# State space loop: order of TensorE's work in a step, lag of the additions, and which states ScalarE scales

### What is the reference?

```python
def _L1_attn_ref(x, W_in, conv_w, conv_b, W_delta, b_delta, W_B, W_C, W_out, A_log, D):
    xp = x @ W_in
    x_gate, x_in = jnp.split(xp, 2, axis=-1)
    x_in = jax.nn.silu(x_gate) * x_in
    xc = ...            # causal convolution over time, 4 taps, each channel by itself
    x_in = jnp.swapaxes(xc, 1, 2)
    delta = jax.nn.softplus(x @ W_delta + b_delta)
    Bm = x @ W_B
    Cm = x @ W_C
    A = -jnp.exp(A_log)
    def step(h, inputs):
        d_t, b_t, c_t, xt = inputs
        dA = jnp.exp(d_t[..., None] * A)
        h = dA * h + (d_t * xt)[..., None] * b_t[:, None, :]
        y_t = jnp.einsum('bn,bdn->bd', c_t, h)
        return (h, y_t)
    ...
    y = jnp.swapaxes(ys, 0, 1) + D * x_in
    return y @ W_out
```

### What does the change do?

Four things change together. States 4, 8 and 10 to 14 go to ScalarE (before: every even state from 2 on). VectorE adds state i-2 after scan i (before: i-1), and ScalarE scales state i-3 (before: i-2). In TensorE's step the gathering, the skip product and the work for the next batch stand ahead of the projection `outputs_of(i)`. The work for the next batch is in other steps, with B and C last; ahead of the loop B and C come behind the gates, the sizes and x.

```diff
-        BY_ACT = (2, 4, 6, 8, 10, 12, 14)
+        BY_ACT = (4, 8, 10, 11, 12, 13, 14)
-        SKIP_AT = RESIDUAL_AT = 1
+        DVE_LAG, ACT_LAG, GATHER_LAG = 2, 3, 2
+        RESIDUAL_AT, SKIP_AT = 1, 2
-        PREPARE = [("xnT", 0), ("b", 0), ("c", 0), ("gate", 0), ("gate", 1), ("delta", 0), ("delta", 1), ("x", 0),
-                   ("x", 1), ("conv", 0), ("conv", 1)]
-        PE_SIDE = {0: [0], 1: [1, 2], 2: [3], 3: [4], 4: [5], 5: [6], 6: [7], 7: [8], 8: [9], 10: [10]}
+        PREPARE = [("xnT", 0), ("gate", 0), ("gate", 1), ("delta", 0), ("delta", 1), ("x", 0), ("x", 1),
+                   ("conv", 0), ("conv", 1), ("b", 0), ("c", 0)]
+        PE_SIDE = {0: [0], 1: [1], 2: [2], 3: [3], 4: [4], 5: [5], 6: [6], 7: [7], 9: [8], 11: [9], 12: [10]}
-        uses = [(job, half, 0) for job, half in PREPARE]
+        HEAD = PREPARE[:7] + PREPARE[9:] + PREPARE[7:9]
+        uses = [(job, half, 0) for job, half in HEAD]
...
 # VectorE
-            side = {8: [(gated, 0)], 9: [(gated, 1)], 11: [(rates,)]}
+            side = {6: [(gated, 0)], 7: [(gated, 1)], 10: [(rates,)]}
-                if i and (i - 1) % DS in BY_DVE:
-                    add(i - 1)
+                if i >= DVE_LAG and (i - DVE_LAG) % DS in BY_DVE:
+                    add(i - DVE_LAG)
...
 # ScalarE
             tokens_turned(0)
             std_of(act, TT, NT)
-            b_out(0)
-            c_out(0)
             for half in range(HALVES):
                 gate_in(0, half)
             gates(0)
...
             softs(0)
+            b_out(0)
+            c_out(0)
             for half in range(HALVES):
                 convolved(0, half)
-            side = {3: [(tokens_turned,)], 4: [(b_out,), (c_out,)], 5: [(gate_in, 0)], 6: [(gate_in, 1), (gates,)],
-                    7: [(sizes, 0)], 8: [(sizes, 1)], 10: [(softs,)], 12: [(convolved, 0)], 14: [(convolved, 1)]}
+            side = {2: [(tokens_turned,)], 3: [(gate_in, 0)], 4: [(gate_in, 1), (gates,)], 5: [(sizes, 0)],
+                    6: [(sizes, 1)], 8: [(softs,)], 10: [(convolved, 0)], 12: [(convolved, 1)], 13: [(b_out,)],
+                    14: [(c_out,)]}
-                if i >= 2 and (i - 2) % DS in BY_ACT:
-                    scale(i - 2)
+                if i >= ACT_LAG and (i - ACT_LAG) % DS in BY_ACT:
+                    scale(i - ACT_LAG)
...
 # TensorE
             for i in range(N_STEPS):
                 b, n = divmod(i, DS)
-                outputs_of(i)
-                if i >= 2 and (i - 2) % DS in BY_ACT:
-                    gather(i - 2)
+                if i >= GATHER_LAG and (i - GATHER_LAG) % DS in BY_ACT:
+                    gather(i - GATHER_LAG)
                 if n == SKIP_AT:
                     skipped(b)
                 if b + 1 < B:
...
                         if job == "conv":
                             convolve(half, b + 1, 2, DC)
+                outputs_of(i)
```

More of the change, by code:

```diff
@@ L1175, in bank_number @@
         def bank_number(k):
-            return k % len(banks) if k < len(PREPARE) else 0
+            return k % len(banks) if k < len(HEAD) else 0
         def bank(job, half, b):
@@ L1293, in _ @@
                         job(b + 1, *args)
-                if i and (i - 1) % DS in BY_DVE:
-                    add(i - 1)
+                if i >= DVE_LAG and (i - DVE_LAG) % DS in BY_DVE:
+                    add(i - DVE_LAG)
                 if n == RESIDUAL_AT and b:
                     residual(b - 1)
-            add(N_STEPS - 1)
+            for i in range(N_STEPS - DVE_LAG, N_STEPS):
+                if i % DS in BY_DVE:
+                    add(i)
             residual(B - 1)
@@ L1442, in _ @@
                         job(b + 1, *args)
-                if i >= 2 and (i - 2) % DS in BY_ACT:
-                    scale(i - 2)
-            scale(N_STEPS - 2)
+                if i >= ACT_LAG and (i - ACT_LAG) % DS in BY_ACT:
+                    scale(i - ACT_LAG)
+            for i in range(N_STEPS - ACT_LAG, N_STEPS):
+                if i % DS in BY_ACT:
+                    scale(i)
         @block.tensor
@@ L1486, in convolve @@
                     last.then_inc(misc_full, 1)
-            for job, half in PREPARE[:-HALVES]:
+            for job, half in HEAD[:-HALVES]:
                 project(job, half, 0)
@@ L1544, in _ @@
                             convolve(half, b + 1, 2, DC)
-            gather(N_STEPS - 2)
+                outputs_of(i)
+            for i in range(N_STEPS - GATHER_LAG, N_STEPS):
+                if i % DS in BY_ACT:
+                    gather(i)
 def program(nc, A, out):
```

### What does the profiler show before the change?

The page is one execution under the profiler, slowest core; times in us unless marked ns, Lnnn a source line. Parts: engine busy times, 40 slices in busy tenths (PEclk is TensorE's granted clock), DMA queues, the critical chain, the costliest instruction groups (busy, mean ns, idle before and its releaser), DMA issues. The chain is left out here.

```text
span 778.2 us, 12879 instructions
## 1 busy us (share of the span) xinstructions
PE 597.5 (77%) x4469; PEld 448.9 (58%) x4469; DVE 504.2 (65%) x965; ACT 380.0 (49%) x770; POOL 358.4 (46%) x251
## 2 busy tenths in 40 slices
PE   2287999999984578756589988989988646888880
PEld 0144555565552568652366776766777536877770
DVE  7468687777634555424477987987999675544443
ACT  2025666655664133324777578578566312333332
POOL 6204040140000057742586786874785004777771
PEclk9999999999999579996799999999999756999996
DMA  2704022040000711122132132132130250111125
GB/s 89 197 3 162 2 93 73 12 155 3 3 2 14 285 31 45 47 73 72 38 98 66 56 91 77 55 93 68 56 103 24 77 221 27 45 47 46 46 45 172
DMA packets 43876, 56.63 MB, mean 73 GB/s; under 512 B 5104, under 2 KB 31024, under 8 KB 43824
## 3 DMA queue, kind: packets, MB, share of 16 engines
q1 hardware_dynamic: 38976, 46.57, 18.7%
q0 software_dynamic: 4608, 9.19, 4.3%
q10 hardware_dynamic: 240, 0.20, 0.1%
HBM read 35.81 MB, written 7.34 MB: 55 GB/s over the span
## 5 line engine op out<-in xcount | busy, mean ns | idle before, releaser
L1322 POOL TENSOR_TENSOR m_inflow<-m_dx,m_b_all 128x1024 f32<-128x1024 f32 x64 | 151.7, 2392 | 40.5 <-DVE m_state L1287 40.0
L1504 PEld LDWEIGHTS m_z<-pack_later_f,m_state 128*128 128x128 f32 x1024 | 125.4, 197 | 44.3 <-issue 35.4
L986 POOL DMA_INDIRECT f_xs<-f_tokens,f_token x62 | 69.0, 1113 | 177.1 <-DVE f_token L867 158.8
L1287 DVE TENSOR_TENSOR_SCAN m_state<-m_decay,m_inflow 128x1024 f32<-128x1024 f32 x64 | 144.2, 2277 | 5.9 <-POOL m_inflow L1322 4.8
L1504 PE MATMUL m_z<-pack_later_f,m_state 128*128 128x128 f32 x1024 | 129.7, 282 | 16.5 <-DVE m_state L1287 16.5
L350 DVE TENSOR_REDUCE a_row_max<-a_mx 128x2 f32<-128x256 f32 (+3 forms) x128 | 102.4, 820 | 46.5 <-PE a_mx L635 46.1
L491 ACT ACTIVATE a_probs<-a_st 128x512 f32<-128x512 f32 x160 | 91.8, 596 | 67.9 <-PE a_st L607 66.0
L1437 ACT ACTIVATE m_decay<-m_rate,m_a_neg 128x511 f32<-128x511 f32 x128 | 82.6, 689 | 30.1 <-DVE m_state L1287 29.9
L1000 POOL DMA_INDIRECT f_pair_y<-f_y,f_pair x62 | 68.3, 1102 | 30.6 <-ACT f_y L958 19.0
L633 PE MATMUL a_mx<-a_KA,a_QA 96*128 96x128 bf16 (+3 forms) x256 | 67.3, 316 | 17.5 <-DMA a_QA<-a_parts 13.2
L897 DVE TENSOR_TENSOR f_hid<-f_sg,f_p_u 128x384 f32<-128x384 f32 x62 | 34.4, 554 | 71.4 <-PE f_p_u L1063 71.4
(11 more groups left out here) (205 smaller groups left out, 973.6 us busy)
## 6 DMA issues: line engine op xcount, KB each, us to landing
m_b_all<-m_b_kept SPq DMA_DIRECT2D x64, 256.0 KB, 3.2
f_w_all<-in_f_w SPq DMA_DIRECT2D x16, 576.0 KB, 7.7
a_QA<-a_parts SPq DMA_DIRECT2D x44, 128.0 KB
a_KA<-a_parts SPq DMA_DIRECT2D x44, 128.0 KB
f_back<-f_pair_y SPq DMA_DIRECT2D x12, 256.0 KB, 4.1
f_tokens<-f_xn SPq DMA_DIRECT2D x8, 256.0 KB, 2.3
x_sb<-in_x SPq DMA_DIRECT2D x4, 256.0 KB, 4.6
out<-x_sb SPq DMA_DIRECT2D x4, 256.0 KB, 2.4
```

The costliest lines, as they stand in the source:

```text
L986: nc.gpsimd.indirect_dma_start(xs[:, s % RING, :], None, tokens, bass.IndirectOffsetOnAxis(ap=token[:, s:s + 1], axis=0)).then_inc(xs_in[s ...
L1287: nc.vector.tensor_tensor_scan(state[:, i % 3, :, :].rearrange("p h t -> p (h t)"), decay[:, i % 2, :, :].rearrange("p h t -> p (h t)"), i ...
L1322: nc.gpsimd.tensor_tensor(inflow[:, k, :, :], dx[:, b % 2, :, :], b_all[:, k, :] .rearrange("p (o t) -> p o t", o=1) .broadcast_to([P, HAL ...
L1504: last = mm(z[:, i % 2, t * P:(t + 1) * P], state[:, i % 3, half, t * P:(t + 1) * P], w_out[:, half, :], start=(half == 0), stop=(half == ...
```

### How fast was the old version?

| | |
|---|---|
| time, median of 3 | 780.29 us (779.0 to 783.38) |
| the profiled execution: its time, its span | 779.98 us, 778.2 us |
| PE busy | 597.5 us, 77% |
| DVE busy | 504.2 us, 65% |
| ACT busy | 380.0 us, 49% |
| POOL busy | 358.4 us, 46% |
| scan, L1287 | 64 of 2277 ns, started from 382.2 to 602.7 us |
| scaling, L1410 | 112 of 367 ns in the loop |
| addition, L1276 | 343 ns each, four in a step |

### What happened to the run time?

The kernel now needs 1.6% less time.

| | before | after |
|---|---|---|
| median of 4 runs | 781.48 us (779.0 to 783.38) | 767.19 us (765.7 to 772.38) |
| profiled execution, its span | 779.98, 778.2 us | 765.7, 763.9 us |
| ratio to before | | 0.9836, 95% interval 0.98 to 0.9871 |

The kernel became 14.3 us faster by the medians, and the interval of the ratio lies clear of 1. (The median before is 781.48 us with a fourth run, 780.29 with the first three.)

What follows compares the result with a forecast made beforehand. It took TensorE's work to bound the preparing batches (50.01 of 54.5 us busy in the second) and VectorE the last; 6 us in those batches plus 2.4 ahead of the loop minus 1 gave 7.4 us: 773 us, range 765 to 780.

Steps and rivals of the forecast that it cites:

- With the addition two scans later its wait goes off the path.: In the state space loop: VectorE's additions stood 26.2 us for TensorE's newest projection; adding two scans later removes that from the path.
- Only TensorE's own idle time can come back: In the loop's preparing batches: TensorE's work stays, about 4.5 us idle in the second; gains 2.5, 1.7 and 1.7, 6 us.
- TensorE's wait for ScalarE to read the size bank stays, shortened by 1.1 us.: In the loop: TensorE's 7.7 us in three waits remains, less 1.1 us for a scaling no longer following the gates.
- The last batch, 1 us slower, as five states in a row cost TensorE a projection and a gathering each.: Last batch, VectorE already the limit: each such step costs TensorE 2.02 and 1.02 us against a 2.28 us scan; adds 1 us.
- Ahead of the loop, the first inflow 2.4 us earlier.: Before the loop: softplus ends 4.8 us earlier, but convolutions of 3.67 and 3.60 us wait for size banks; gain 2.4 us.
- The way to slower.: Late scalings or table loads hold TensorE, 1.5 us more in each of four batches; B late, 2 us: 788 us, slower 0.08.

### Why was the prediction right in its direction and short in its size?

It forecast 773 us, 765 to 780, and faster with a chance of 0.7. The time was 767.19 us: inside the range, but the gain was 14.3 us where 7.4 were summed. In part that was luck: the batches that prepare the next one gained 16.5 us and not 6, the order ahead of the loop lost 1.5 and did not gain 2.4, and these two misses have opposite signs.

**Main cause of the outcome.** VectorE, which runs all 64 scans, stood idle 13.5 us less in the loop (36.5 to 23.0 us), at the same busy time, and the loop became 14.6 us shorter (226.9 to 212.4). Before, two in-order queues, VectorE's additions and ScalarE's scalings, each waited for TensorE's newest projection, 28.4 and 25.6 us, and the next scan or decay stood behind that wait. After, both read an older projection and the waits are 4.9 and 3.1 us. Neither of the two edits tried alone does this. On the kernel before, VectorE's lag alone took 2.2 us off the loop; the new states for ScalarE alone added 4.5; the two together took off 0.8; with ScalarE's lag as well 9.5. The last 5.1 us came with the new order in TensorE's step, the new steps of the work that prepares the next batch (the preparing work), and the order ahead of the loop; the last of these gave the loop nothing (213.3 us without it, 212.4 with it). Taken out of the final kernel, ScalarE's lag was worth 2.1 us of loop, VectorE's 3.7, the choice of states 7.9. TensorE's projection first in its step, with the preparing work left in its new steps, made the loop 26.2 us longer; with that work in its old steps as well, and the old order ahead of the loop, it was only 5.1. So the order in the step and the steps of that work belong together. The loop's times are of one execution each, and 2 us are barely clear. Not tried: ScalarE's lag alone, both lags with the old states on the kernel before, and TensorE's new order with the old steps.

**"With the addition two scans later its wait goes off the path."** The wait went, but by itself this freed next to nothing: with only that edit the loop became 2.2 us shorter, as the scans waited 21.2 us for decays that came late while ScalarE stood 29.6 us for the same projection. The prediction looked at one of two parallel waits. It summed the whole change, so this step did not spoil the sign, but it put the cause on VectorE alone.

**Only TensorE's own idle time can come back: the step that failed.** The prediction took a batch that prepares the next one to be about 54 us and TensorE's idle time in the second to be 4.5, and expected 2.5 us from the first and 1.7 from each of the others, 6 us in all. Its stretches were cut at 442.5, 497 and 551 us, where the batches begin at 442.46, 500.12 and 559.18. The three batches really took 60.3, 57.7 and 59.1 us and fell by 8.6, 4.1 and 3.8: 16.5 us in place of 6. TensorE's idle time in them was 17.42 us before (7.03, 5.19 and 5.20) and 9.57 after, so it gave 7.9 us, more than the 6 expected. The other 8.6 came out of TensorE's busy time (159.6 to 151.0 us), which the prediction took as fixed; the first batch alone gained more than its idle time. A part of this is a shift of projections past the cuts: the first batch has 22 records of matrix multiplications fewer and the last 20 more. Over the whole loop idle time fell by 7.1 us (24.3 to 17.2) and busy time by 7.5 (202.7 to 195.2), for the same work and nearly the same number of records (1270 and 1266). Taken line by line the busy times add up to 218.3 us before and 214.6 after, so about half of the 7.5 are shorter durations or missing records and the rest more overlap of one line's work with the next; the profile models these durations, and why they fell stays open. What idle time is left, 2.41 of 53.56 us in the second batch after, says that little more is to be won there by order alone.

**TensorE's wait for ScalarE to read the size bank stays, shortened by 1.1 us.** It stayed and hardly became shorter: 7.7 us before, 7.2 after, in three waits each.

**The last batch, 1 us slower, as five states in a row cost TensorE a projection and a gathering each.** Right in kind, too small: 49.9 to 51.8 us. Before, VectorE was busy for 47.4 of its 49.9 us, not for 50.87 of 51.7: that stretch began 8 us ahead of the batch. With five states in a row on ScalarE, TensorE starts a projection every 2.65 us (projection and gathering) against a scan's 2.28, and VectorE stands 4.1 us before its last addition. With the old states put back this batch took 49.1 us, and the side batches 10.6 us more: the choice of states pays only where it keeps scalings out of the steps with ScalarE's table loads and copies. With the old states one scaling behind the gates made TensorE wait 3.44 us at once.

**Ahead of the loop, the first inflow 2.4 us earlier.** Wrong in sign, by two terms. The first scan came 30.3 us into the stage in place of 28.8. The gates were copied 3.6 us earlier (360.35 against 363.91 us), and softplus, forecast to end 4.8 us earlier, started 3.5 us earlier (371.27 against 374.76). But the first inflow stands behind the convolutions, and the first of them, now held by the size bank, started at 369.12 against 369.38: that wait, which the prediction names, left 0.3 us of the 2.4. Then it took 5.37 us in place of 3.67: TensorE had idled 1.03 and 0.29 us just ahead of it, and its granted clock was 0.72 in 369 to 375 us, where it was 1.00 before; 0.72 is a stretch partly at 1.2 and partly at 2.4 GHz. Five kernels with this order show the 5.37 us, six with B and C in front 3.67; that the idle time lowered the clock was not tested by itself. With B and C in front again the first scan came 29.1 us into the stage, and the kernel took 763.89 us. The Trainium skill, "TensorE: Matmul & The Clock Gate", section "What's actually happening", says that a clock gate halves the array's clock unless recent work has been busy enough; these rows agree. The prediction priced both convolutions at full clock.

**The way to slower.** It feared that the preparing work and the gatherings ahead of each output hold TensorE, and that B comes late. The first did not come: no gathering waited for a scaling in the kernel after, and with the output's projection first in the step the kernel was slower, 795.1 us. The second came in part: after the first batch, scans waited 4.9 us in two waits of 2.5 for an inflow, and GpSimd stood 14.4 us in three waits for B's trip through memory.

### What carries over to other kernels?

When several in-order queues read the newest result of one engine, try a step of slack for all of its readers; here, with one reader relieved, the next one's wait took its place. Judge such edits together, and take each out of the finished kernel as well as adding it to the old one: here a lag was worth 8.7 us in one order and 2.1 in the other. Cut stretches at the events that bound a batch, the first scan here, before an idle time is read from them.

### What was not expected of the hardware?

A table load took 1.28 us and the function behind it started at once: in the final kernel with the old states put back, the load began at 451.49 and the gates' function at 452.79, 1.30 us later. The Trainium skill, "ScalarE: Activation LUTs", section "What ACT_TABLE_LOAD costs", gives about 1283 ns for the load, as here, and about 1380 ns more for a drain. No row here shows that second part, and here the measurement decides. By the figure for the drain in that section of the Trainium skill, four switches a batch would cost 5.5 us more, an estimate.

Gaps of 1.03 and 0.29 us in TensorE's queue ahead of the loop were followed by a stretch at a granted clock of 0.72, in which one group of eight matrix multiplications took 5.37 us in place of 3.67. The 1.7 us lost are more than the gaps together.
